# Moving the attention weight loads to SyncE's queue and spreading the weight casts

## The edit

The loads of wk, wv and wo for the attention branch are issued by SyncE instead of GpSimd, with semaphores of their own and the same waits. The four casts at the start of every chunk are replaced by one cast after every fourth slot (80 in the second phase instead of up to 128, the rest being issued where an expert starts), and every cast now waits for all matmuls emitted before it.

```diff
@@ -194,7 +194,7 @@
     D = {}
     for nm in ("ysetup", "yx0", "yx1", "yscr0", "yscr1", "yxna", "ytr",
                "yxnf0", "yxnf1", "yout0", "yout1",
-               "gsetup", "gwk", "gwv", "gwo",
+               "gsetup", "ywk0", "ywv0", "ywo",
                "gp0", "gp1", "gp2", "gp3", "gp4", "gp5", "gp6", "gp7",
                "gcw0", "gcw1", "gcw2", "gcw3",
                "yw10", "yw11", "yw12", "gcast", "gcastw"):
@@ -256,6 +256,7 @@
                         return
                     pc = cast_pieces[cast_idx[0]]
                     cast_idx[0] += 1
+                    wg.need(g, T.tok)
                     if pc[0] in ("kv", "wo"):
                         wg.need(g, D["gcast"].tok)
                         sem = D["gcast"]
@@ -602,16 +603,16 @@
                 own = kind == "own"
                 gj = ci * KT + j
 
-                @block.gpsimd
-                def _(g, ci=ci, j=j, gj=gj):
-                    wg.need(g, tok_cast_kv)
+                @block.sync
+                def _(y, ci=ci, j=j, gj=gj):
+                    wy.need(y, tok_cast_kv)
                     if gj >= 1:
                         pci, pjj = (gj - 1) // KT, (gj - 1) % KT
-                        wg.need(g, tok_t_kv[(pci, pjj)])
-                    tok_y_wk[(ci, j)] = D["gwk"].inc(g.dma_start(
+                        wy.need(y, tok_t_kv[(pci, pjj)])
+                    tok_y_wk[(ci, j)] = D["ywk0"].inc(y.dma_start(
                         bass.AP(wkb, 0, [[KT * P, P], [1, KT * P]]),
                         bass.AP(wkc, j * P * KT * P, [[KT * P, P], [1, KT * P]])))
-                    tok_y_wv[(ci, j)] = D["gwv"].inc(g.dma_start(
+                    tok_y_wv[(ci, j)] = D["ywv0"].inc(y.dma_start(
                         bass.AP(wvb, 0, [[KT * P, P], [1, KT * P]]),
                         bass.AP(wvc, j * P * KT * P, [[KT * P, P], [1, KT * P]])))
 
@@ -750,14 +751,14 @@
             def au_wo(ci, hh):
                 kind, c = chunks[ci]
 
-                @block.gpsimd
+                @block.sync
                 def _(y, ci=ci, hh=hh):
-                    wg.need(y, tok_cast_kv)
+                    wy.need(y, tok_cast_kv)
                     if hh == 0 and (ci - 1, 1, ATT - 1) in tok_t_wo:
-                        wg.need(y, tok_t_wo[(ci - 1, 1, ATT - 1)])
+                        wy.need(y, tok_t_wo[(ci - 1, 1, ATT - 1)])
                     if hh == 1:
-                        wg.need(y, tok_t_wo[(ci, 0, ATT - 1)])
-                    tok_g_wo[ci] = D["gwo"].inc(y.dma_start(
+                        wy.need(y, tok_t_wo[(ci, 0, ATT - 1)])
+                    tok_g_wo[ci] = D["ywo"].inc(y.dma_start(
                         bass.AP(wob, 0, [[KT * MMW, P], [1, KT * MMW]]),
                         bass.AP(woc, hh * P * KT * MMW,
                                 [[KT * MMW, P], [1, KT * MMW]])))
@@ -855,6 +856,8 @@
             def au_tick():
                 au_slot[0] += 1
                 emit_attn_units(au_slot[0] * len(attn_units) // SLOTS_TOTAL)
+                if au_slot[0] % 4 == 0:
+                    emit_cast_pieces(1)
 
             for gi in range(NCH):
                 e, c = gi // NFCH, gi % NFCH
@@ -862,10 +865,6 @@
                 gcob0 = gi * NCOB
 
                 emit_w2_pieces(e, 0, gpc[0])
-                @block.gpsimd
-                def _(g):
-                    wg.need(g, T.tok)
-                emit_cast_pieces(4)
 
                 @block.sync
                 def _(y, e=e, c=c, sl=sl, gi=gi):
```

## The computation

```python
xn = _layernorm(x, axis=-1)                 # x: (4, 4096, 1024) f32
# attention-like branch, H=16 heads of D=64
k_real = (xn @ Wk).reshape(B, T, H, D);  v = (xn @ Wv).reshape(B, T, H, D)
k = exp(1j * k_real * 10);  rotors = exp(1j * t * freqs)
step(v, binder, probe) = real(cumsum(v * binder, axis=1) * probe) / sqrt(t + 1)
k_shifted = roll(k, 1, axis=1), first row 0
a = (gate[:,0] * step(v, rotors, conj(rotors))
     + gate[:,1] * step(v, conj(k_shifted), k)) @ Wo
# expert branch, 8 experts, d_ff 4096, all computed, the argmax one kept
for e in range(8):
    y = gelu(xn @ w1[e] + b1[e]) @ w2[e] + b2[e]
    out += where(argmax(router) == e, expert_w, 0) * y
return x + a + out
```

## The kernel as it stood

| | |
|---|---|
| time, median of 3 | 6600.74 us (6546.9 to 6619.48) |
| profiled execution, its own time | 6302.57 us |
| its span (slowest core) | 6301.0 us |
| PE busy | 4192.4 us (67%) |
| ACT busy | 1747.2 us (28%) |
| DVE busy | 1428.5 us (23%) |
| POOL busy | 509.6 us (8%) |
| queue of GpSimd's DMAs | 450.96 MB, 34.1% of 16 engines' span |
| queue of SyncE's DMAs | 355.74 MB, 17.3% of 16 engines' span |
| granted TensorE clock, mean of a core | 0.888 to 0.891 |

### Its profile

One profiled execution on the slowest core, in us unless ns is written; L12 is line 12 of the kernel. 1 busy time (PEld: TensorE's weight loads), 2 busy tenths in 40 slices (PEclk: granted clock), 3 DMA queues, 4 the chain that ended last, 5 costly groups with the idle time before them and its releaser, 6 DMA issues.

```text
span 6301.0 us, 52383 instructions; the slowest of 8 cores (6243.8 to 6301.0 us)
## 1 busy us (share of the span) xinstructions
PE 4192.4 (67%) x18224; PEld 1857.2 (29%) x18224; DVE 1428.5 (23%) x2651; ACT 1747.2 (28%) x2240; POOL 509.6 (8%) x863
## 2 busy tenths in 40 slices
PE   1022377877787767866886777847785766887883
PEld 0022233333333323322332333323332322333331
DVE  2133112111221212111112231122210322113221
ACT  0011123333332333222332332233221333223330
POOL 0000000000000000000001000100001000010000
PEclk9999988998898888987998888978897888998996
DMA  5965754445355444554457354655448354563333
GB/s 72 116 100 91 151 138 132 139 140 140 113 142 141 121 118 123 153 121 112 136 152 150 112 133 135 152 123 145 119 134 159 107 118 116 152 160 116 124 106 130
DMA packets 363441, 810.04 MB, mean 129 GB/s; under 512 B 71080, under 2 KB 246440, under 8 KB 329392
## 3 DMA queue, kind: packets, MB, share of 16 engines
q0 software_dynamic: 238016, 450.96, 34.1%
q1 hardware_dynamic: 125168, 355.74, 17.3%
HBM read 930.36 MB, written 157.29 MB: 173 GB/s over the span
## 4 chain that ended last, share of the span: by engine, by line
PE 51%; ACT 16%; DMA 15%; DVE 9%; issue 5%; another core or an unknown queue 2%; POOL 1%; DVEq 1%; ACTq 0%; SPq 0%; POOLq 0%
PE f_y L983 24%; PE f_h L922 19%; ACT L116 7%; DMA a_wv<-wvc 7%; DMA w1ring<-w1c 4%; DMA ln_x<-xfh 2%; PE a_kv L632 2%; ACT f_h L116 2%; PE a_kv L637 2%; DVE accf L116 1%; ACT a_bnt L116 1%; DVE ln_stg L116 1%; ACT a_bnp L116 1%; DMA o_x<-xown 1%
## 5 line engine op out<-in xcount | busy, mean ns | idle before, releaser
L922 PE MATMUL f_h<-f_xn,w1ring 128*128 128x512 bf16 x8192 | 1960.6, 398 | 904.3 <-ACT f_h L116 778.6
L983 PE MATMUL f_y<-f_w,f_h 128*128 128x512 bf16 x8192 | 1783.3, 380 | 51.8 <-DVE accf L116 51.8
L116 ACT ACT_TABLE_LOAD x432 | 554.3, 1283 | 3561.4 <-PE f_h L922 1511.9
L922 PEld LDWEIGHTS f_h<-f_xn,w1ring 128*128 128x128 bf16 x8192 | 812.8, 101 | 2038.1 <-issue 1215.8
L983 PEld LDWEIGHTS f_y<-f_w,f_h 128*128 128x128 bf16 x8192 | 801.0, 98 | 1027.6 <-issue 69.4
L116 ACT ACTIVATE f_h<-f_h,b_s 128x512 bf16<-128x512 f32 x1024 | 703.5, 687 | 758.3 <-PE f_h L922 731.8
L845 POOL DMA_DIRECT2D f_w<-w2c x512 | 271.0, 532 | 3987.1 <-PE f_y L983 3893.0
L116 DVE TENSOR_SCALAR a_tA<-a_bnp 128x512 f32<-128x512 f32 x64 | 27.3, 427 | 2124.1 <-ACT a_bnt L116 2124.1
L116 DVE SCALAR_TENSOR_TENSOR accf<-f_y,se_tm,accf 128x512 bf16<-128x512 f32 x224 | 168.1, 750 | 1261.4 <-PE f_y L983 1240.8
L632 PE MATMUL a_kv<-a_xn,a_wk 128*128 128x512 bf16 x512 | 157.8, 464 | 439.0 <-DMA a_wv<-wvc 439.0
L413 PE MATMUL ln_tr<-ident_s,ln_xn 128*128 128x128 f32 x256 | 62.1, 424 | 418.5 <-DVE ln_xn L116 418.5
(11 more groups left out here) (72 smaller groups left out, 1551.1 us busy)
## 6 DMA issues: line engine op xcount, KB each, us to landing
f_w<-w2c POOLq DMA_DIRECT2D x512, 512.0 KB, 4.0
w1ring<-w1c SPq DMA_DIRECT2D x256, 1024.0 KB, 5.1
w1c<-w POOLq DMA_DIRECT2D x64, 1024.0 KB, 38.9
w2c<-w POOLq DMA_DIRECT2D x128, 512.0 KB, 14.6
f_xn<-xnscr SPq DMA_DIRECT2D x32, 1024.0 KB, 7.9
a_wk<-wkc POOLq DMA_DIRECT2D x64, 256.0 KB, 4.3
a_wv<-wvc POOLq DMA_DIRECT2D x64, 256.0 KB, 4.6
ln_x<-xfh SPq DMA_DIRECT2D x16, 512.0 KB, 6.6
```

The source lines that it names most:

```text
L116: ins = fn(*a, **k)
L922: ins = t.matmul(hps[ctg % NHPS][:, 0:FCH], w1ring[:, slot * KT * W1CO + kt * W1CO + ct * P: slot * KT * W1CO + kt * W1CO + (ct + 1) * P], ...
L983: ins = t.matmul(yps[tt][:, 0:MMW], hsb[:, kc * FCH + tt * P: kc * FCH + (tt + 1) * P], w2ring[:, slot * KCG * MMW + k2 * MMW: slot * KCG ...
```

## On the chip

The kernel now needs 8.6% less time.

| | before | after |
|---|---|---|
| time, median | 6514.83 us (10 runs, the three of the table above among them) | 5938.35 us (9 runs) |
| ratio | 1 | 0.9145, 95% interval 0.9082 to 0.9207 |
| span of the profiled execution | 6301.0 us | 5788.6 us |
| granted TensorE clock, mean of a core | 0.888 to 0.891 | 0.921 to 0.924 |

The account below looks back on a forecast made before the run. TensorE was taken to set the pace; 439 + 20 + 20 - 75 gave about 400 us off 6600.74, so 6190 us was predicted, range 5980 to 6340.

Parts of the forecast that it names:

- The 439 us of waits should nearly all go: TensorE's idle time before attention tiles, 439.0 us in 23 waits for their weights, nearly all gone with loads on SyncE's queue.
- 20 us for matmuls that run slowly after a wait: Eight attention matmuls behind a wait took 3.57 us against 1.89, the clock being low; 20 us counted as gain.
- 20 us less of waits for w1ring: TensorE's waits for w1ring, 125.2 us before, may shrink by 20 us as casts come singly.
- 75 us lost to bursts of forced casts: From the fourth expert on, about 14 casts forced at its start slow w1ring loads: 15 us for each of five experts.
- The rival, that bursts and single casts eat the gain: Forced bursts hold TensorE 300 us, 80 single casts delay w1ring loads 200 us: about 6640 us; chance of slower 0.04.

## Afterwards

### Why the direction was right and the size was not

**The main cause.** The time fell because the loads of the attention tiles' weights left the queue in which they stood behind the weight casts. With the loads moved alone the kernel took 0.9292 of before; TensorE's 439.0 us of waits for these weights vanished though the casts were as bunched as ever. With the casts spread, each waiting for TensorE, and the loads left where they were it took 0.9973, and the wait was still 420.5 us. With the loads left on the old queue but put ahead of the four casts of a chunk it took 0.9423, the wait being 94.3 us. So it was the order in one queue, and not the load on the DMA engines, that made TensorE wait for these weights.

**The 439 us of waits should nearly all go: right.** The wait is absent from the profile after. The reason given, that the loads are issued behind the casts and land behind them, was right too: before, a 256 KB load of wv behind four casts took 55.3 us to land while two 1 MB loads issued just ahead of and behind it on SyncE's queue took 11.7; with only the queue changed, no wv load took more than 18.2.

**20 us for matmuls that run slowly after a wait: right mechanism, mis-sized.** The attention matmuls took 291.0 us before and 242.0 after, 49.0 less, since their mean fell from 464 and 407 ns to 379. Before, TensorE's granted clock was 0.62 of full speed over the 63 us that held one such wait, in which it was busy for 11.77 us, so that part of them ran at the lower of its two levels, 1.2 and 2.4 GHz; eight matmuls behind the wait took 3.57 us where eight undisturbed ones take 1.89. The forecast looked at the first group of a tile, 1.68 us slower after a wait, and does not say how many it counted: for each of the 23 waits it would have been 38.6 us. The first groups lost 36.8 us in all and the second ones, which it left out, 12.2. The profile of the kernel before had the size in its table of groups: means of 464 and 407 ns beside 380 for the second matmul, times 512 each, give an estimate of 57 us.

**20 us less of waits for w1ring, the two blocks of w1 that SyncE's queue loads ahead: right in direction, the number in part luck.** On the slowest cores the wait fell by 16.9 us (125.2 to 108.3), but the forecast meant the time outside the bursts of the next paragraph, and the 108.3 hold 35.1 us inside them. The two halves of the change pull apart here: moving the loads alone raised the wait to 191.1 us, presumably because TensorE no longer stood idle while the bunched casts ran, and spreading the casts as well, without the new wait, brought it to 101.6.

**75 us lost to bursts of forced casts: mis-sized, and the step that failed.** Casts still missing when an expert starts are issued there together. I charged 15 us to each of the last five experts because these bursts would slow the w1 loads. They did slow them: in the burst of the sixth expert, 15 casts, with the DMA engines busy for 108 us, a w1 load took 11.3 us to land where the median of the run is 6.3. But most of that was hidden by the loads being issued ahead: TensorE waited 5.7 us for w1ring in it, and 35.1 us in all five bursts, 7.0 us each. Together with the 20 us above, the forecast had the wait for w1ring rise by 55 us over the run; it fell by 16.9. A late second matmul, which the forecast's sum did not hold, most likely cost 3.6 us in one burst and nothing in the sixth expert's, where at most some 6 us of room were left. A kernel without the wait that delays the casts was no faster (0.9187 against 0.9145, overlapping intervals), but its bursts are the same, so it says nothing of their price.

With 49 for 20, and 17 less of waits for w1ring, bursts included, for the 20 and the 75, the sum is 439 + 49 + 17 + 9 (less waiting for the Gelu), 514 us; the profiled spans differ by 512.4 of 6301.0, or 8.1%. The timed ratio is 0.9145.

**The range, 5980 to 6340 us, missed 5938.35 us.** The forecast was a reduction of 6.2%. It was subtracted from a median of three runs, 6600.74 us, which became 6514.83 with ten; 6.2% off that is about 6110, so some 80 of the 252 us between 6190 and 5938.35 are the baseline. Another 125 or so are the sum: 8.1% instead of 6.2% off 6514.83 is about 5985. The rest is the distance of the medians from the profiled pair. The profiled execution of 6302.57 us had given warning, and the low end should have been nearer to that time less 400 us, about 5900.

**The rival, that bursts and single casts eat the gain,** did not come true: 300 us for bursts and 200 for delayed w1ring loads were named, and the waits for w1ring in the whole run are 108.3 us, of which the bursts hold 35.1.

The Trainium skill, in "DMA: Bandwidth & Descriptors", section "Issuing engines are not separate DMA queues", says that DMAs of all issuing engines run on the same 16 engines, and that several issuing engines save only the time to initiate. By that rule the move should be worth little; the measurement differs, 7.1% for the move alone, and it decides: in these runs a small load waited for the casts issued before it on its own queue, and the move took it out from behind them. What the rule says of bandwidth no run here tests; both kernels moved 810 MB.

### What to carry to other kernels

Look at what stands ahead of a small, urgent load in its queue, in two ways: transfers already issued (a landing far above the median, here 55.3 beside 4.6 us; check that somebody waited for it, since the longest of all, 74.4 us, cost nothing) and instructions that hold the issuing engine on a semaphore. Move such loads to a queue in which less stands ahead of them when they are needed, or put them ahead of the bulk work; the first alone brought 7.1% here, the second alone 5.8%. Spreading the bulk transfers, each held for TensorE, without doing either brought nothing; once the urgent loads were out of the way, spreading was worth about 1%.

### What the runs showed of the hardware that I had not expected

- With the DMA engines busy without a pause (share 1.00 for 108 us, 200 GB/s) for the casts of one queue, eight loads of 1 MB on another queue still landed in 8.5 to 12.8 us, median 11.3, where the median of the run was 6.3. Issued ahead, they cost TensorE 5.7 us of waits in that stretch.
- The queue, not the engines, decided the tail: issued within 8 us, a 256 KB load behind four casts took 55.3 us to land and two 1 MB loads on the other queue took 11.7. Over the whole run the median of the small loads was lower on the casts' queue (4.6 against 6.4).
- Even a wait of 5.87 us left eight matmuls behind it at 3.57 us instead of 1.89, so a short wait costs nearly 2 us more than its row says.
